# The last layer of a four-layer convolution kernel: which engine filters which image, where batch norm is applied, and in what order GpSimd and the stores are fed

## What was changed

It is in the last layer, but for one small instruction.

- PE filters images 2 and 3 (`TENSOR_IMAGES3`), each tap of an image by four matmuls of 64x64 blocks of the diagonal matrix (`QUARTERS3`); it waits for each image's normalisation by itself. ACT rectifies each in four pieces of 64 partitions.
- DVE filters image 0. Image 1 is filtered by ACT and POOL for `POOL_TAPS3` = 6 taps and by DVE for the other three.
- For images 0 and 1 the first batch norm is part of the filter: the weights are multiplied by its scale once, in the first layer (`dw3s`), its offset is added with tap 0, and the rectification is a maximum inside the pruning product. ACT no longer rectifies these two.
- DVE normalises images 0 and 1 (now counted on `s_zc`), ACT 2 and 3; ACT makes the first two tap products for POOL between its two normalisations.
- DVE prunes image 0 and then 2, does the three taps of image 1, and prunes 1 and 3. The pointwise matmuls lie in other banks, and the last result is rectified, reduced, added and stored in two halves of 512 pixels.

```diff
 XPROJ_BANKS = [6, 7, 4, 5]
-POOL_TAPS3 = 8
+POOL_TAPS3 = 6
+TENSOR_IMAGES3 = [2, 3]
+QUARTERS3 = [(0, 0, 0, 0), (1, 0, 0, 1), (0, 1, 1, 1), (1, 1, 1, 0)]
...
         pk = small[:, 424:440].rearrange("p (a i) -> p a i", a=4)
+        peaks = small[:, 444:446]
+        dw3s = small[:, 480:498]
...
+        def pw3_bank(b, h):
+
+            return (4, 0)[h] if b == 0 else (6, 2)[h]
+
...
             dst = h3[:, i, :].rearrange("p (y x) -> p y x", y=H)
-            wt = col("dw3_w", i // 2 * 9 + tap)
+            wt = dw3s[:, tap:tap + 1]
             if tap == 0:
-                return eng.tensor_scalar(acc3, tap3_view(i, tap), wt, None, ALU.mult)
-            if i == 3:
+                return eng.tensor_scalar(acc3, tap3_view(i, tap), wt, bn_off[:, 2:3], ALU.mult, ALU.add)
+            if i == 1:
...
             sp.dma_start(pw3w, w["pw3_w"].rearrange("(k p) c -> p k c", p=P)).then_inc(s_w3, 16)
-            for n, i in enumerate((0, 2, 1, 3)):
+            for n, i in enumerate((0, 2, 1)):
...
                 sp.dma_start(out[b, h * P:(h + 1) * P], X[:, h, b, :]).then_inc(s_out, 16)
-            sp.wait_ge(s_out, 64)
+            for c in range(2):
+                sp.wait_ge(s_x_new, 28 + c)
+                sp.dma_start(out[1, P:2 * P, c * BANK:(c + 1) * BANK], X[:, 1, 1, c * BANK:(c + 1) * BANK]).then_inc(s_out, 16)
+            sp.wait_ge(s_out, 80)
...
             group_means(3)
-            pe.wait_ge(s_z, 12)
...
             pe.wait_ge(s_taps, 2)
-            for c in range(2):
+            for n, i in enumerate(TENSOR_IMAGES3):
+                pe.wait_ge(s_z, 9 + n)
...
                     dy, dx = divmod(tap, 3)
-                    y0 = PAD - 1 + dy + 16 * c
-                    m = pe.matmul(psum[:, c, :], tap3[:, tap, :], Z[:, 2, y0:y0 + 16, PAD - 1 + dx:PAD - 1 + dx + W],
-                                  start=(tap == 0), stop=(tap == 8))
-            m.then_inc(s_dwt, 1)
+                    for c, half, bank, to in QUARTERS3:
+                        y0 = PAD - 1 + dy + 16 * c
+                        rows = slice(64 * half, 64 * half + 64)
+                        m = pe.matmul(psum[64 * to:64 * to + 64, 2 * n + bank, :], tap3[rows, tap, rows],
+                                      Z[rows, i, y0:y0 + 16, PAD - 1 + dx:PAD - 1 + dx + W], start=(tap == 0), stop=(tap == 8))
+                m.then_inc(s_dwt, 1)
...
                         for k in range(HALVES):
-                            m = pe.matmul(psum[:, (2 + 4 * b + 2 * mh + c) % 8, :], pw3w[:, k, mh * P:(mh + 1) * P],
+                            m = pe.matmul(psum[:, pw3_bank(b, mh) + c, :], pw3w[:, k, mh * P:(mh + 1) * P],
                                           h3[:, 2 * k + b, c * BANK:(c + 1) * BANK], start=(k == 0), stop=(k == 1))
-                    m.then_inc(s_pw3, 1)
+                        if c == 1 or (b, mh) == (1, 1):
+                            m.then_inc(s_pw3, 1)
...
                     return
-                for i in range(4) if layer < 3 else (0, 2):
+                if layer == 3:
+                    for i in (0, 1):
+                        v.tensor_scalar(z_inner(i), Xi[:, i], grs[:, i:i + 1], gnb[:, i:i + 1], ALU.mult, ALU.add).then_inc(s_zc, 1)
+                    return
+                for i in range(4):
...
                                 hats[:, kx].rearrange("p k g -> p (k g)"), ALU.mult).then_inc(s_wk, 1)
+            v.tensor_scalar(dw3s[:, 0:9], col("dw3_w", 0, 9), bn_inv[:, 2:3], None, ALU.mult)
...
             group_norm(3, [(1, 1), (3, 1)])
-            dve.wait_ge(s_z, 12)
+            dve.wait_ge(s_zc, 13)
...
-            def keep_hidden(a_, i):
-                dve.wait_ge(s_h3, a_ + 1)
+            def keep_hidden(i):
+                if i in TENSOR_IMAGES3:
+                    dve.wait_ge(s_h3, TENSOR_IMAGES3.index(i) + 1)
+                else:
+                    dve.wait_ge(s_dw3, i + 1)
                 keep = keep_flags(0, i, h3[:, i, :], DW_THRESH)
-                v.tensor_scalar(h3[:, i, :], h3[:, i, :], keep, None, ALU.mult).then_inc(s_kept, 1)
...
+                v.tensor_scalar(h3[:, i, :], h3[:, i, :], 0.0, keep, ALU.max, ALU.mult).then_inc(s_kept, 1)
+
+            for tap in range(9):
+                if tap:
+                    me.upto(tap_n)
+                ins = filter3(v, 0, tap)
+                if tap < 8:
+                    tap_n = me.add(ins)
+                else:
+                    ins.then_inc(s_dw3, 1)
+            keep_hidden(0)
+            keep_hidden(2)
             dve.wait_ge(s_dwa, L0_PRODUCTS + POOL_TAPS3)
-            filter3(v, 3, 8).then_inc(s_dw3, 1)
-            keep_hidden(2, 1)
-            keep_hidden(3, 3)
-            for a_, i in enumerate((0, 2, 1, 3)):
+            for tap in range(POOL_TAPS3, 9):
+                if tap > POOL_TAPS3:
+                    me.upto(tap_n)
+                ins = filter3(v, 1, tap)
+                if tap < 8:
+                    tap_n = me.add(ins)
+                else:
+                    ins.then_inc(s_dw3, 1)
+            keep_hidden(1)
+            keep_hidden(3)
+            for a_, i in enumerate((0, 2, 1)):
...
                 v.scalar_tensor_tensor(xv, o3[:, i, :], keep, xv, ALU.mult, ALU.add).then_inc(s_x_new, 1)
+            for c in range(2):
+                dve.wait_ge(s_o3, 4 + c)
+                n = me.add(v.tensor_reduce(peaks[:, c:c + 1], o3[:, 3, c * BANK:(c + 1) * BANK], AX.X, ALU.max))
+            me.upto(n)
+            keep = pk[:, 3, 3:4]
+            me.link(v.tensor_scalar(keep, peaks[:, 0:1], peaks[:, 1:2], PW_THRESH, ALU.max, ALU.is_ge))
+            for c in range(2):
+                xv = X[:, 1, 1, c * BANK:(c + 1) * BANK]
+                v.scalar_tensor_tensor(xv, o3[:, 3, c * BANK:(c + 1) * BANK], keep, xv, ALU.mult, ALU.add).then_inc(s_x_new, 1)
...
                 if zc is None:
-                    for i in (1, 3):
-                        a.activation(z_inner(i), Xi[:, i], ACT.Identity, scale=grs[:, i:i + 1], bias=gnb[:, i:i + 1]).then_inc(s_z, 1)
...
             group_norm(3, None)
-            act.wait_ge(s_z, 12)
...
+            def normalise3(i):
+                a.activation(z_inner(i), Xi[:, i], ACT.Identity, scale=grs[:, i:i + 1], bias=gnb[:, i:i + 1]).then_inc(s_z, 1)
+
+            def tap_product3(tap):
...
                     act.wait_ge(s_dwa, L0_PRODUCTS + tap - 1)
-                a.activation(tap3_tmp[tap % 2].rearrange("p (y x) -> p y x", y=H), tap3_view(3, tap),
...
+                dst = tap3_tmp[tap % 2].rearrange("p (y x) -> p y x", y=H)
+                if tap == 0:
+                    ins = a.activation(dst, tap3_view(1, tap), ACT.Identity, scale=dw3s[:, tap:tap + 1], bias=bn_off[:, 2:3])
+                else:
+                    ins = a.activation(dst, tap3_view(1, tap), ACT.Copy, scale=dw3s[:, tap:tap + 1])
+                ins.then_inc(s_dwp, 1)
+
+            def rectify(n):
+                act.wait_ge(s_dwt, 3 + n)
+                for c, half, bank, to in QUARTERS3:
+                    rows = slice(64 * half, 64 * half + 64)
+                    ins = a.activation(h3[rows, TENSOR_IMAGES3[n], c * BANK:(c + 1) * BANK], psum[64 * to:64 * to + 64, 2 * n + bank, :],
+                                       ACT.Relu, scale=bn_inv[rows, 3:4], bias=bn_off[rows, 3:4])
+                ins.then_inc(s_h3, 1)
+
+            normalise3(2)
+            act.wait_ge(s_zc, 14)
+            act.wait_ge(s_zb, 3)
+            tap_product3(0)
+            tap_product3(1)
+            normalise3(3)
+            for tap in range(2, POOL_TAPS3):
+                tap_product3(tap)
+            rectify(0)
+            rectify(1)
+            for n, i in enumerate((0, 2, 1)):
...
                 act.wait_ge(s_pw3, n + 1)
-                bank = (2 + 4 * b + 2 * h) % 8
+                bank = pw3_bank(b, h)
...
                              scale=bn_inv[:, 4 + h:5 + h], bias=bn_off[:, 4 + h:5 + h]).then_inc(s_o3, 1)
+            for c in range(2):
+                act.wait_ge(s_pw3, 4 + c)
+                a.activation(o3[:, 3, c * BANK:(c + 1) * BANK], psum[:, pw3_bank(1, 1) + c, :], ACT.Relu,
+                             scale=bn_inv[:, 5:6], bias=bn_off[:, 5:6]).then_inc(s_o3, 1)
...
                 if tap == 0:
-                    g.tensor_copy(h3[:, 3, :], tap3_tmp[0]).then_inc(s_dwa, 1)
+                    g.tensor_copy(h3[:, 1, :], tap3_tmp[0]).then_inc(s_dwa, 1)
...
                     pool.wait_ge(s_dwa, L0_PRODUCTS + tap)
-                    g.tensor_tensor(h3[:, 3, :], h3[:, 3, :], tap3_tmp[tap % 2], ALU.add).then_inc(s_dwa, 1)
+                    g.tensor_tensor(h3[:, 1, :], h3[:, 1, :], tap3_tmp[tap % 2], ALU.add).then_inc(s_dwa, 1)
```

More of the change, by code:

```diff
@@ L1507, in keep_flags @@
                 return pk[:, 2 * a_ + 1, i:i + 1]
-            def keep_hidden(a_, i):
-                dve.wait_ge(s_h3, a_ + 1)
-                keep = keep_flags(0, i, h3[:, i, :], DW_THRESH)
```

(46 more changed lines are left out.)

## The computation

```
h = depthwise 3x3 convolution of gn(x), padding 1, one filter per channel, plus dw_b
h = relu(batch_norm_1(h))                  # inv = g * rsqrt(v + 1e-5); h * inv + (b - m * inv)
h = h, but 0 for each (image, channel) whose largest |h| is under 4.0
o = 1x1 convolution (256 -> 256 channels) of h, plus pw_b
o = relu(batch_norm_2(o))
o = o, but 0 for each (image, channel) whose largest |o| is under 0.001
x = x + o
```

## Baseline

| | us |
|---|---|
| median of 3 runs | 846.25 |
| lowest and highest | 844.39, 847.61 |
| the profiled execution | 846.58 |
| its span, from the first to the last instruction | 844.9 |
| busy in the span: PE | 692.0 (82%) |
| DVE | 559.9 (66%) |
| ACT | 330.7 (39%) |
| POOL | 350.5 (41%) |

### Profiler output for the unedited kernel

The page is one execution under the profiler, slowest core; times in us unless marked ns, Lnnn a source line. Parts: engine busy times, 40 slices in busy tenths (PEclk is TensorE's granted clock), DMA queues, the critical chain, the costliest instruction groups (busy, mean ns, idle before and its releaser), DMA issues.

```text
span 844.9 us, 8797 instructions
## 1 busy us (share of the span) xinstructions
PE 692.0 (82%) x3446; PEld 376.2 (45%) x3446; DVE 559.9 (66%) x616; ACT 330.7 (39%) x454; POOL 350.5 (41%) x196
## 2 busy tenths in 40 slices
PE   1959346987986799999799999597999988898666
PEld 0656145777983465443211555243533343243222
DVE  6895878993957335301235323699999998762797
ACT  3603680002000433001344111379889867421433
POOL 5620029998650532000000000519999979400260
PEclk9989769999999899999978999798999999899789
DMA  5059100085102713900216300200000000000002
GB/s 177 0 80 153 17 2 1 1 118 97 24 1 73 251 74 144 402 27 1 100 65 209 125 1 0 80 0 1 1 1 1 1 1 2 1 1 1 13 0 99
DMA packets 37622, 49.51 MB, mean 59 GB/s; under 512 B 2628, under 2 KB 25988, under 8 KB 36252
## 3 DMA queue, kind: packets, MB, share of 16 engines
q1 hardware_dynamic: 37580, 48.94, 21.3%
HBM read 28.19 MB, written 10.49 MB: 46 GB/s over the span
## 4 chain that ended last, share of the span: by engine, by line
PE 50%; DVE 29%; POOL 8%; issue 5%; ACT 4%; DMA 3%; SPq 0%; POOLq 0%; DVEq 0%; ACTq 0%
DVE psum L406 14%; PE psum L822 8%; PE psum L760 6%; PE psum L932 3%; PE psum L793 3%; POOL arena L1930 3%; PE psum L1031 3%; PE psum L736 3%; POOL arena L1933 3%; PE psum L1059 2%; PE psum L918 2%; PE psum L896 2%; DVE psum L436 2%; PE psum L1154 2%; PE psum L695 2%
## 5 line engine op out<-in xcount | busy, mean ns | idle before, releaser
L406 DVE SCALAR_TENSOR_TENSOR psum<-arena,psum 128x1024 f32<-128x1024 f32 x120 | 154.6, 1289 | 3.8
L2006 POOL TENSOR_TENSOR arena<-arena 128x1024 f32<-128x1024 f32 x72 | 143.6, 2029 | 11.0 <-ACT arena L1773 10.4
L760 PE MATMUL psum<-arena 128*128 128x128 f32 x800 | 93.6, 277 | 12.9 <-DVE arena L477 8.9
L760 PEld LDWEIGHTS psum<-arena 128*128 128x128 f32 x800 | 88.6, 142 | 17.8 <-DVE arena L477 10.9
L477 DVE TENSOR_TENSOR arena<-arena,psum 128x2048 f32<-128x2048 f32 x38 | 83.9, 2285 | 17.4 <-ACT psum L1673 13.5
L1031 PE MATMUL psum<-arena 64*64 64x512 f32 x704 | 90.0, 627 | 0.9 <-ACT arena L1817 0.9
L1773 ACT ACTIVATE arena<-arena 128x1024 f32<-128x1024 f32 x76 | 87.2, 1179 | 4.5 <-POOL arena L2006 4.5
L1965 POOL MEMSET arena<- 128x864 f32 x1 | 0.8, 836 | 197.1 <-DVE arena L1403 197.1
L822 PE MATMUL psum<-arena 128*128 128x512 f32 x144 | 63.8, 602 | 0.0
L477 POOL TENSOR_TENSOR arena<-arena 128x2048 f32<-128x2048 f32 x12 | 43.6, 3651 | 13.5 <-PE psum L760 13.4
L747 PE MATMUL psum<-arena 128*128 128x128 f32 x162 | 21.4, 294 | 31.2 <-DVE arena L1312 31.2
(11 more groups left out here) (229 smaller groups left out, 1278.3 us busy)
## 6 DMA issues: line engine op xcount, KB each, us to landing
arena<-fc_w_dram SPq DMA_DIRECT2D x10, 1024.0 KB, 11.9
bounce<-arena SPq DMA_DIRECT2D x32, 256.0 KB, 2.0
arena<-bounce SPq DMA_DIRECT2D x32, 256.0 KB, 5.3
arena<-arena SPq DMA_DIRECT2D x16, 480.0 KB
arena<-x_dram SPq DMA_DIRECT2D x4, 512.0 KB, 5.0
out_dram<-arena SPq DMA_DIRECT2D x4, 512.0 KB, 2.6
arena<-sp_w_dram SPq DMA_DIRECT2D x1, 1152.0 KB
arena<-arena SPq DMA_DIRECT2D x8, 140.0 KB
```

The source lines that it names most:

```text
L406: return eng.scalar_tensor_tensor(dst, tap_view(t, a, b), wt, filter_acc, ALU.mult, ALU.add)
L760: m = pe.matmul(psum[:, 4 * hf + xx // 4, xx % 4 * P:(xx % 4 + 1) * P], prods[n % NB][:, xx * P:(xx + 1) * P], ident, start=(first and xx ...
L2006: g.tensor_tensor(dst, dst, tap_tmp(n), ALU.add).then_inc(s_ta, 1)
```

## Measured

The edit saved 1.3% of the run time.

The changed kernel takes 834.32 us (median of four runs, 832.93 to 835.93) against 845.32 for the kernel before (four runs, 842.76 to 847.61): a ratio of 0.987, interval 0.984 to 0.991. The forecast was 836.9 with a range from 833.5 to 840.5. The profiled execution of the changed kernel took 835.93 with a span of 834.2, that of before 846.58 with 844.9.

The account below looks back on a forecast made before the run. DVE bounds before PE's block, PE after it, taking turns. DVE's 8.7 us plus the store's 0.6 give 9.3, taking 846.58 to 837.3; the median lies 0.33 lower, so 836.9, range 833.5 to 840.5.

Parts of the forecast that it names:

- The bound: Last layer: DVE bounds before PE's pointwise block, PE after it; the two take turns where they could overlap.
- DVE's list: DVE's work in the last layer, redone from 794.65: twelve taps instead of nineteen, ending at 833.1 instead of 841.82.
- The term of 8.7 us: DVE's end in the last layer: 833.1 instead of 841.82, 8.7 us less.
- The new wait: Image 0's pruning product on DVE, issued during a POOL addition, waits for that addition to end: 1.5 us, other end 0.
- The rival without a wait: Image 0's pruning product on DVE doesn't wait for POOL: 1.5 us less, time 835.4; chance 0.30.
- The store: Last store, half as large and with its first half leaving earlier, lands sooner: gain 0.6 us, bounds 0 and 1.3.
- POOL and ACT: Last layer: POOL's sum ready at 811.2, cover 2.8 us; ACT drains image 2 in 2.39 us, to 809.6, wanted at 811.8.
- PE: Last layer: filtering ends at 814.4 or 815.8; first pointwise batch takes 6.9 us, second ends at 829.6; DVE never waits.
- The three rivals about a late or slow PE: PE's filtering: images late, up to 840.5, chance 0.16; half clock throughout, 850.6, 0.04; blocks in turns, 878, 0.02.
- The scaled weights in layer 0: One small DVE instruction in layer 0, covered by DVE's 2.4 us wait for PE; uncovered 0.2 us, at most 1.4.
- the bound that was set: Layer 0's small DVE instruction for scaled filter weights: at most 1.4 us if it waits for POOL.

Follow-up runs that it names:

- e11: Changed kernel plus four and four unread matmuls around the last group norm's means, so PE's taps start at full clock: 836.22 us, ratio 0.989 to the kernel before.
- e1: Changed kernel, but PE filters images 2 and 3 with whole 128x128 matrices and ACT drains each in one piece: 849.78 us, ratio 1.005 to the kernel before.
- e9: Changed kernel, but ACT instead of DVE makes the pruning products of images 0 and 1: ratio 0.986 to the kernel before, stretch 39.9 us.
- e2: Changed kernel, but ACT again rectifies images 0 and 1 in place before DVE's maximum: 836.74 us, ratio 0.989 to the kernel before.
- e4: Changed kernel, but ACT normalises image 3 before making POOL's first two products: 835.08 us, ratio 0.986 to the kernel before.
- e6: Changed kernel with POOL_TAPS3 at 5 instead of 6: 837.12 us, ratio 0.988 to the kernel before.
- e3: Changed kernel, but the last result is rectified, reduced, added and stored whole: 835.69 us, ratio 0.988 to the kernel before.
- e5: Changed kernel with POOL_TAPS3 at 8 instead of 6: 840.74 us, ratio 0.993 to the kernel before.
- e7: Changed kernel plus eight and eight unread matmuls on PE around the last group norm's means: 838.72 us, ratio 0.991 to the kernel before.
- e10: Changed kernel with ACT making the pruning products of images 0 and 1, plus eight and eight unread matmuls on PE: ratio 0.986 to the kernel before.
- e12: Changed kernel with ACT making the pruning products of images 0 and 1, plus four and four unread matmuls on PE: 834.30 us, ratio 0.985 to the kernel before.

## Afterwards

### Why the prediction was right, point by point

**The bound.** That DVE carries the path before PE's block, and that the change lets the two overlap, held. e11 shows it from one side (a faster PE gives nothing) and e1 from the other (a slower one costs at once). DVE's lead is small: of the 2.85 us taken off DVE in e9 only 0.7 came out, and from there PE was the bound.

**DVE's list.** From the coefficients to DVE's end the prediction had 38.45 us, and the trace has 38.17 (831.76 - 793.59). Normalisations 1.57 (forecast 1.54), nine taps 11.97 (11.9), the three taps behind 3.9 (3.9), the results of images 0, 2 and 1 7.9 (7.9), image 3 in halves 2.9 (2.9). The four prunings with the wait are what is short. The term of 8.7 us measured 9.0.

**The new wait.** Forecast 1.5, measured 1.35 (2.10 less 0.75). The forecast let the product begin when the addition ends; in the change and in e2 it ended 0.55 us behind the addition, 0.2 sooner than that. The prediction had to choose between the earlier trace rows, from another layer and another shape, was right: e4 and e6 bring the 0.75 back by moving POOL's additions, which rules out that the combined maximum and product is itself a slower instruction. The rival without a wait (835.4) is refuted by this, though its time lies nearer to the median; that is chance (see the end of this part). The rule of the Trainium skill that was weighed there (SBUF — State Buffer, Who interferes with whom) fits in both directions: the later of the two waits, DVE in the change (2.10 against 0.75), POOL in e4 (2.68 against 2.38).

**The store.** 2.44 us behind DVE against 3.1: 0.64, forecast 0.6; e3 finds 1.0 for the halves together with the wait for ACT that they avoid.

**POOL and ACT.** POOL's sum was ready 16.5 us behind the coefficients (797.68 + 12.45 - 793.59), as forecast (811.2 - 794.65), with 2.6 us of cover. ACT's drain of an image was mis-sized: 3.11 us, forecast 2.39. It stayed hidden, but the cover was 1.3 us (done at 809.33, wanted at 810.60) and not the 2.2 of the prediction; in e4, where the drain starts 1.1 later and DVE comes 1.35 earlier, it is gone.

**PE.** 18.64 us for both images, forecast 18.5 to 19.9; pointwise batches 7.14, forecast 6.9. The three rivals about a late or slow PE are refuted: 0.31 us of idle time between the batches, no wait on DVE.

**The scaled weights in layer 0.** One small instruction, expected to be hidden behind DVE's wait for PE, at 0.2 bare and at most 1.4 if it waits for POOL. Layer 0, after:

```profile
138.13 3.85 DVE L1330 TENSOR_TENSOR arena<-arena 128x1152 f32<-128x1152 f32 x1
...
140.84 3.63 POOL L1976 TENSOR_TENSOR arena<-arena 128x1152 f32<-128x1152 f32 x1
141.90 2.59 DVE L1332 TENSOR_SCALAR arena<-arena 128x9 f32<-128x9 f32 x1
...
144.41 4.47 DVE L485 TENSOR_TENSOR arena<-arena,psum 128x2048 f32<-128x2048 f32 x2
```

It ends with POOL's addition (144.49 and 144.47), later than the bound that was set; that it waits for POOL is read from this, and no run moves the addition. DVE's next work starts 2.43 us behind the products (138.13 + 3.85 to 144.41), before 2.37 (128.26 + 14.22 to 144.85), so the price is under 0.1 us, for the reason given.

**What is left.** The median came 2.6 us under the forecast. 0.35 of that is the stretch; the rest lies before it, where the change adds nothing but that hidden instruction, and where two profiles of the unchanged kernel also differ by 1.4 us. So this rest says nothing for or against the mechanism, and the range holds the median only by the 1.9 us that it allows for spread. Where the executions part can be seen in the second layer, where PE works at its lower clock for a longer or a shorter time. Table by stretch of e9, then of e11:

```profile
415.00:480.00 65.00, 57.72 (x262) 17.09 (x263) 27.73 (x52) 25.30 (x34) 0.00 (x0) 0.87 0.37 130
```

```profile
415.00:480.00 65.00, 59.24 (x312) 22.37 (x313) 30.52 (x52) 26.03 (x35) 0.00 (x0) 1.00 0.37 130
```

With a mean granted clock of 0.87 e9 does 262 records of PE in these 65 us and has its coefficients at 795.67; with 1.00 e11 does 312 and has them at 786.23. The other profiles keep to this order: 0.87 goes with 794.0 to 795.2, 0.89 with 792.4 to 793.8, 0.92 with 790.3 and 790.6 (e1, e5), 0.97 with 789.4 (e2), if the 1.5 us of their extra matmuls are taken off e7 and e10. The change has 0.89. No run sets this clock by itself, so that it is the whole reason is not shown.

### What to carry to other kernels

When two engines take turns on the path, moving work from one to the other pays until both end together; here DVE and PE were within 0.5 us of each other after the change, so the next gain needed both to be cut (e12), and each cut alone gave 0.7 us or nothing. Before trusting a difference of 1%, find an instant that the edit can't touch and measure from there: the stretch repeated to 0.1 us where whole executions spread by several. An edit that does reach ahead of that instant, as in e7 and e10, has a cost that the stretch hides. And count an engine's queue order as a cost: two more products on ACT put its drain 5 us later and cost more than the two taps that they took off DVE.

### What the runs showed of the chip

A piece of 64x512 from PSUM through ACT takes 0.60 us where nothing but PSUM is read the earlier trace rows, and 0.78 (3.11 for four) with a scale and a bias per partition, the "psum,arena" of the rows above. The Trainium skill (ScalarE: Activation LUTs, What ACT_TABLE_LOAD costs) says that each such operand adds about 93 ns; two of them on each 0.60 make 3.1 for the four, an estimate from that page and the earlier trace rows, and the trace agrees. This is the term that the prediction took from the wrong row.

A DVE instruction of nine columns took 2.59 us beside a POOL addition that had 2.57 to run (141.90 to 144.47), where the product of 1024 columns took 2.10 beside one with 1.56 to run: how long DVE is held went with what POOL still had to do, and not with how small DVE's instruction is.

Idle times of PE of 2.96 and 3.08 us (e2, e5) were each followed by granted clocks of 0.58 and 0.60 over the next 4 us, and gaps of 0.97 and 1.85 us (e11) by batches at full speed. The cost, 1.7 us in both (8.83 against 7.14, 15.68 against 14.01), comes on top of the gap.
